# One exponential for two steps in the first application of a graph kernel

## The chip, the cores and the metric

The kernel runs on one core of a Trainium2 chip. The metric is the device time of one execution in microseconds (us). Engines are named as in the profile: PE is TensorE (matmul), PEld its weight loads, DVE is VectorE, ACT is ScalarE, POOL is GpSimd, SP is SyncE, which here only issues DMAs.

## The reference

Two graph layers over 4096 nodes with 256 features; adj is a 4096 x 4096 matrix of zeros and ones. The first layer builds attention weights for four heads of width 64 and applies them twice, with a small MLP behind each application. The change touches only the first application.

```
Xw = einsum('hnd,hde->hne', Xh, W)
f1, f2 = Xw . V[:, 0], Xw . V[:, 1]              # one number a node and head
sig = sigmoid(f1[:, :, None] + f2[:, None, :])
att = softmax(adj * sig where adj, over j)       # 4 heads x 4096 x 4096
Xa = einsum('hij,hjd->hid', att, Xw)             # first application
...                                              # batchnorm, MLP
Y = einsum('hij,hjd->hid', att, Yh)              # second application
...                                              # MLP, layernorm
out = x @ w0 + (A x) @ w1 + (A A x) @ w2 + (A A A x) @ w3   # second layer, A = adj
```

The sigmoid is computed as a tanh of half the argument, and exp(0.5 * tanh) replaces exp(sigmoid), since the constant factor drops out of the softmax.

## The kernel before

**Blocks and steps.** The first application runs in four blocks b = 0 to 3 (a half of the 4096 output nodes and one of two pairs of heads). A block has 8 iterations j of 4 steps t, so 32 steps; a step takes 128 source nodes against 2048 output nodes for two heads. Whatever belongs to a step sits in slot t of `ring`, four slots of two heads of 2048 f32 columns in each of 128 partitions. So a slot is used again four steps later.

**What a step is.** ScalarE (`scores`, L884) writes two tanh of 2048 columns into the slot (L905) and one exp of 4096 columns over both heads (`exps`, L878). The order written there is: tanh of head 0 of step t, then the exp of step t-1, then tanh of head 1 of step t. VectorE (`first`, L1296) copies 128 values (`keep_lhs`, L1160), then multiplies each head by the mask (`mask_scores`, L1150, L1158), 2048 columns each. TensorE (`step`, L640) makes the weighted sums in psA (L654) and the denominators in psB (L663), 16 matmuls each, and raises `contracted[t]`. SyncE writes the slots of odd t to memory (`spill`, L363, one DMA of 2 MB) for the second application, and loads masks of one byte an element into the two slots of `mask8` (t % 2).

**What ScalarE waits for.** Before the first tanh of step t: `contracted[t]` of the slot's use before; for odd t also `spilled[t]`; in block 0 also `values_ready` >= 4j + t - 2.

**Block 0** makes the inputs beside the attention. TensorE computes a tile of values with the f2 column in it after each step (`ahead`, L610; `value_tile`, L580; once in four steps also `chunk_f1`, L598, L606). VectorE copies it out after the masks of a step (`behind`, L1137, `kept_values`, L1123, L1120 and L1121). After the masks of step number s it copies out tile s + 3, and the tanh of step s needs tile s, so tanh s waits for the masks of step s - 3. VectorE also turns the f32 adjacency of the next step into bytes (`take_bytes`, L1283, L1294) ahead of each pair of masks; SyncE's `keep_bytes` (L366) loads 1 MB of it a step, stores the bytes, and spills the odd step before when t is even.

**Blocks 1 to 3.** SyncE follows `read_masks` (L425): in each step it waits for `masked[t]`, loads the next mask, spills if t is odd, and in blocks 2 and 3 serves `sum_stage` (L413). That one loads four quarters of the byte matrix at t == 0 (four DMAs of 256 KB), and VectorE (`sum_quarters`, L1261) adds three pairs of them at t == 1 and makes two more sums at t == 3, into `sums8`, of which the fifth is the same buffer as the first. The sums serve the second layer. In block 1 (28 times) and in the first step of four iterations of block 2, POOL issues `convert` (L1719), which turns 1 MB of f32 adjacency into bytes by DMA. In the first steps of a block VectorE also closes the block before (`end_parts`): `read_sums` after step 0, two reciprocals of 512 columns after steps 1 and 2, and copies, a product and statistics after steps 3 to 7. TensorE may begin the new block only after `read_sums` (`evacuated`).

Of the kernel before, what the change touches and what calls it, by code (L numbers as in the profile page):

```python
# [33 lines left out]
SPAN = 2048  # L34
# [45 lines left out]
def gnn_kernel(nc, xT, adjT, head_w, head_wT, v12, params, enc_wT, dec_wT, hop_w, out):  # L80
# [96 lines left out]
    spare = placer(mask_at)  # L177
    quarter_in = spare("quarter_in", [P, 4, STEPS * BANK], U8, 1)
    sums8 = [spare(f"sums8_{k}", [P, STEPS * BANK], U8, 1) for k in range(4)]
    sums8.append(sums8[0])  # L180
    prd = placer(early_hop)
    yT = prd("yT", [P, 2, PAIRS, CHUNK])
    products = [prd("products0", [P, CT, HOPS * F]), prd("products1", [P, CT, HOPS * F])]
# [2 lines left out]
    with ctx:  # L186
# [107 lines left out]
        def sums_before(o):  # L294
            return 16 * ITERS + START if o < SUMS - 1 else 0
# [38 lines left out]
        def _(sp):  # L334
# [25 lines left out]
            def load_mask(at, t, slot):  # L360
                sp.dma_start(mask8[:, slot].rearrange("p (h x) -> p h x", h=QUARTERS), at).then_inc(mask_in[t], 16)

            def spill(it, t):  # L363
                sp.dma_start(scores_dram[ds(it, 1), t // 2].rearrange("a p x -> p (a x)"),
                             ring[:, t].rearrange("p h i -> p (h i)")).then_inc(spilled[t], 16)

            def keep_bytes(j):

# [46 lines left out]
            def sum_stage(b, j, t):  # L415

                q = (b - PAIRS) * ITERS + j
                if t == 0:
                    if q:
                        store_sums(q - 1, (3, 4))  # L420
                    load_quarters(q)
                elif t == 2:
                    store_sums(q, (0, 2, 1))

            def read_masks(b, j, last):  # L425

                it = b * ITERS + j
                for t in range(STEPS):

                    ahead, then = t + 2 - STEPS * (t >= 2), j + (t >= 2)  # L430
                    half = b // PAIRS
                    if last and t >= 2:
                        half, then = (b + 1) // PAIRS, 0
                    sp.wait_ge(masked[t], 2 * it + 2)
                    if half < HALVES:
                        if half and isinstance(then, int) and then % 2 == 0 and ahead == 0:
                            sp.wait_ge(converted[then // 2], 16 * 2 * STEPS)
                        load_mask(adj8_step(half, then, ahead), ahead, t % 2)
                    if t % 2:
                        spill(it, t)  # L440
                    if b >= PAIRS:
                        sum_stage(b, j, t)

# [48 lines left out]
                             ).then_inc(inv_in, 16)  # L492

            for t in (1, 3):
                sp.wait_ge(spilled[t], 16 * APP + START)
                sp.wait_ge(masked[t], 2 * APP)
            for b in range(BLOCKS):
                second(b, 0)
# [362 lines left out]
        def _(act):  # L861
# [15 lines left out]

            def exps(use, t):  # L878

                both = ring[:, t].rearrange("p h i -> p (h i)")  # L880
                act.wait_ge(tanh_done[t], 2 * use + 2)
                act.activation(both, both, ACT.Exp, scale=0.5).then_inc(exp_done[t], 1)  # L882

            def scores(a, b, j, t):  # L884


                q, it = b % PAIRS, b * ITERS + j
                use = a * APP + it

                act.wait_ge(contracted[t], use + START)  # L890
                if t % 2:
                    act.wait_ge(spilled[t], 16 * it + START)
                initial = a == 0 and b == 0
                if initial:
                    act.wait_ge(values_ready, max(1, j * STEPS + t - 2))
                for hh in range(2):
                    f1 = f1_rows[:, q, hh]
                    if initial and j == 0 and t == 0:
                        act.wait_ge(f1_wide, hh + 1)
                        f1 = (psA, psB)[hh][:, :]  # L900
                    elif initial and j == 0 and t == 1:
                        act.wait_ge(f1_copied, hh + 1)
                    elif isinstance(j, int) and not initial:
                        act.wait_ge(f1_in[hh], 16 * (a * BLOCKS + b))
                    act.activation(ring[:, t, hh], f1, ACT.Tanh,  # L905
                                   bias=f2_half[:, ds(j * STEPS + t, 1), 2 * q + hh], scale=0.5
                                   ).then_inc(tanh_done[t], 1)
                    if a == 0 and hh == 0 and (b or t or not isinstance(j, int) or j):

                        exps(use if t else use - 1, (t - 1) % STEPS)  # L910
                if a == 1:
                    for hh in range(2):
                        act.wait_ge(tanh_done[t], 2 * use + hh + 1)
                        act.activation(ring[:, t, hh], ring[:, t, hh], ACT.Exp, scale=0.5).then_inc(exp_done[t], 1)  # L914
# [47 lines left out]
            for b in range(1, BLOCKS):  # L962
                for t in range(STEPS):
                    scores(0, b, 0, t)
                    if t == 1:
                        load_f1((b + 1) % BLOCKS)
                with act.Fori(1, ITERS) as j:
                    for t in range(STEPS):
                        scores(0, b, j, t)

            exps(APP - 1, STEPS - 1)


            for t in (0, 2):
# [7 lines left out]
                               ACT.Copy).then_inc(inv_copied, 1)  # L982
            act.wait_ge(weights_in, 3 * 16)
            act.wait_ge(coefficients_ready, 1)
            act.wait_ge(spilled[1], 16 * APP + START)
            mlp("enc", PARAMS.index("enc_mlp_b"))
            with act.Fori(0, CHUNKS // 2) as i:
                for c in range(2):
# [94 lines left out]
        def _(dve):  # L1083
# [66 lines left out]
            def mask_scores(a, use, t, m, heads=(0, 1)):  # L1150

                for hh in heads:

                    if a == 0:
                        dve.wait_ge(exp_done[t], use + 1)
                    else:
                        dve.wait_ge(exp_done[t], APP + 2 * (use - APP) + hh + 1)
                    dve.tensor_tensor(ring[:, t, hh], ring[:, t, hh], m, ALU.mult).then_inc(masked[t], 1)  # L1158

            def keep_lhs(use, t, j, q):  # L1160
# [100 lines left out]
            def sum_quarters(q, t):  # L1261

                a11, a12, a21, a22 = [quarter_in[:, k].bitcast(I32) for k in range(4)]
                to = [tile[:].bitcast(I32) for tile in sums8]
                if t == 1:
                    dve.wait_ge(quarters_read, 16 * ITERS + 16 * 4 * (q + 1))
                    for o in range(3):
                        dve.wait_ge(sums_stored[o], sums_before(o) + 16 * q)
                    if q:
                        dve.wait_ge(sums_stored[4], sums_before(4) + 16 * q)  # L1270
                    dve.tensor_tensor(to[0], a21, a22, ALU.add).then_inc(quarters_summed, 1)
                    dve.tensor_tensor(to[2], a11, a22, ALU.add).then_inc(quarters_summed, 1)
                    dve.tensor_tensor(to[1], a11, a12, ALU.add).then_inc(quarters_summed, 1)
                elif t == 3:
                    dve.wait_ge(sums_stored[3], sums_before(3) + 16 * q)
                    dve.wait_ge(sums_stored[0], sums_before(0) + 16 * (q + 1))
# [545 lines left out]
```

## Time and profile before

| | us |
|---|---|
| median of 3 runs (2330.47 to 2339.76) | 2337.45 |
| profiled execution | 2335.38 |
| its span | 2333.6 |
| first application, tanh L905 from 14.55 to the last exp at | 963.94 |
| PE busy over the span | 2077.7 (89%) |
| ACT busy over the span | 2011.9 (86%) |
| DVE busy over the span | 1540.0 (66%) |

About 2 us lie around the span. The shares of the whole span mix stages: the first application takes the first 965 us, the second ends at about 1560 us, and the rest is the second layer. A stage is read from windows of its own and from the order of work in it.

### The profile page before, as it was taken

How to read it: one execution, taken by the hardware profiler on the slowest of the kernel's cores; microseconds unless marked ns; L12 is line 12 of the kernel's file. 1: busy time of each engine (PE TensorE's matmuls, PEld its weight loads, DVE VectorE, ACT ScalarE, POOL GpSimd, SP SyncE). 2: the span in 40 equal slices, each digit the busy share in tenths (PEclk: the TensorE clock that was granted, in tenths of full speed). 3: DMA queues.
4: the chain of work that ended last, by engine and by line, in shares of the span. 5: the costliest groups of instructions: out<-in, count | busy, mean ns of one | idle time of the engine just before them, and what ended most of it. 6: DMA issues, size and time to landing. Idle time of an engine off the chain costs nothing.

```text
span 2333.6 us, 26347 instructions
## 1 busy us (share of the span) xinstructions
PE 2077.7 (89%) x9836; PEld 1030.0 (44%) x9836; DVE 1540.0 (66%) x1529; ACT 2011.9 (86%) x1103; POOL 101.0 (4%) x130
## 2 busy tenths in 40 slices
PE   6999887777878887789999999979999999999998
PEld 2333222222222222253333333334488888888886
DVE  6988866677778987786676767671245554544556
ACT  7999999999999999859999999944477767777777
POOL 0000010000000000000011110001100000000001
PEclk8999999999999999999999999989999999999999
DMA  7999899887768676628898988813355655464556
GB/s 261 356 344 333 265 208 223 202 271 252 266 261 315 254 267 261 253 88 321 329 356 328 352 330 310 333 50 127 122 176 144 185 158 146 146 205 140 145 172 192
DMA packets 211813, 551.25 MB, mean 236 GB/s; under 512 B 15728, under 2 KB 114416, under 8 KB 188816
## 3 DMA queue, kind: packets, MB, share of 16 engines
q1 hardware_dynamic: 181824, 494.01, 60.3%
q0 software_dynamic: 24192, 37.76, 8.2%
q10 hardware_dynamic: 5712, 18.35, 2.1%
q8 instruction: 53, 0.87, 0.2%
q14 instruction: 32, 0.26, 0.0%
HBM read 390.60 MB, written 193.00 MB: 250 GB/s over the span
## 4 chain that ended last, share of the span: by engine, by line
PE 42%; ACT 25%; issue 14%; DVE 11%; DMA 6%; SPq 1%; ACTq 0%; POOL 0%; DVEq 0%; POOLq 0%
PE psA L835 26%; ACT ring L905 12%; DVE ring L1158 8%; ACT ring L882 7%; ACT ring L914 5%; PE psA L654 5%; PE psB L791 5%; PE psB L663 2%; DMA quarter_in<-adj_scratch 2%; DMA scores_scratch<-ring 2%; PE psB L654 1%; PE psB L818 1%; PE psA L576 1%; DMA ring<-scores_scratch 1%; SPq L406 1%
## 5 line engine op out<-in xcount | busy, mean ns | idle before, releaser
L1158 DVE TENSOR_TENSOR ring<-ring,mask 128x2048 f32<-128x2048 f32 x384 | 862.3, 2286 | 302.0 <-ACT ring L914 148.8
L654 PE MATMUL psA<-ring,lhs 128*64 128x512 f32 x3072 | 725.6, 619 | 194.0 <-DVE ring L1158 176.0
L905 ACT ACTIVATE ring<-f_rows,f_half 128x2048 f32<-128x2048 f32 x382 | 743.1, 1989 | 19.2 <-DMA scores_scratch<-ring 8.6
L835 PE MATMUL psA<-adjr,right 128*128 128x512 f32 x2688 | 616.1, 390 | 1.8 <-issue 1.5
L1053 ACT ACTIVATE adjr<-adj 128x2048 fp32r<-128x2048 uint8 x252 | 465.7, 1911 | 152.6 <-PE psA L835 149.8
L835 PEld LDWEIGHTS psA<-adjr,right 128*128 128x128 f32 x2688 | 502.7, 188 | 106.4 <-issue 2.3
L654 PEld LDWEIGHTS psA<-ring,lhs 128*64 128x64 f32 x3072 | 237.9, 141 | 660.3 <-issue 594.6
L882 ACT ACTIVATE ring<-ring 128x4096 f32<-128x4096 f32 x128 | 461.1, 3602 | 0.0
L663 PE MATMUL psB<-ring,ones 128*32 128x512 f32 x2048 | 246.0, 598 | 0.0
L654 PE MATMUL psB<-ring,lhs 128*64 128x512 f32 x1024 | 228.0, 598 | 13.3 <-DVE ring L1158 10.4
L914 ACT ACTIVATE ring<-ring 128x2048 f32<-128x2048 f32 x128 | 236.5, 1896 | 0.0
L1563 DVE CAST adjr<-adj 128x2048 fp32r<-128x2048 uint8 x60 | 73.6, 1227 | 223.7 <-PE psA L835 195.8
L654 PEld LDWEIGHTS psB<-ring,lhs 128*64 128x64 f32 x1024 | 78.7, 137 | 162.6 <-issue 144.4
L663 PEld LDWEIGHTS psB<-ring,ones 128*32 128x32 f32 x2048 | 53.5, 109 | 181.6 <-issue 181.6
L791 PE MATMUL psB<-hopw,yT 128*128 128x512 f32 x256 | 112.3, 597 | 0.0
L1032 ACT ACTIVATE products<-psB,row_rstd 128x768 f32<-128x768 f32 x32 | 28.8, 900 | 69.7 <-PE psB L791 69.7
L1561 DVE TENSOR_SCALAR adjr<-adj 128x2048 fp32r<-128x2048 uint8 x24 | 29.4, 1227 | 87.6 <-PE psA L835 87.6
L1739 POOL DMA_DIRECT2D mask<-adj_scratch x64 | 48.7, 761 | 802.7 <-DVE ring L1158 415.9
L791 PEld LDWEIGHTS psB<-hopw,yT 128*128 128x128 f32 x256 | 48.6, 192 | 58.1 <-issue 58.1
L1166 DVE COPY lhs<-values 128x128 f32<-128x128 f32 (+1 forms) x256 | 50.7, 218 | 3.3 <-issue 2.4
L1722 POOL DMA_DIRECT2D adj_scratch<-in_adjT x32 | 23.6, 739 | 570.2 <-DVE ring L1158 570.2
L1489 DVE TENSOR_TENSOR yT<-yT,xTc 128x1024 f32<-128x1024 f32 x8 | 9.8, 1225 | 46.9 <-ACT yT L1020 46.8
(141 smaller groups left out, 1010.2 us busy)
## 6 DMA issues: line engine op xcount, KB each, us to landing
scores_scratch<-ring SPq DMA_DIRECT2D x64, 2048.0 KB, 8.4
ring<-scores_scratch SPq DMA_DIRECT2D x64, 2048.0 KB, 9.2
adj<-sums_scratch SPq DMA_DIRECT2D x240, 256.0 KB, 2.7
mask<-in_adjT SPq DMA_DIRECT2D x32, 1024.0 KB, 8.4
mask<-adj_scratch SPq DMA_DIRECT2D x96, 256.0 KB, 3.5
adj<-adj_scratch SPq DMA_DIRECT2D x96, 256.0 KB, 2.7
sums_scratch<-sums SPq DMA_DIRECT2D x80, 256.0 KB, 3.6
quarter_in<-adj_scratch SPq DMA_DIRECT2D x64, 256.0 KB, 4.9
```

Of the source, the lines that this page charges most:

```text
L654: mm = pe.matmul(acc[D * hh:D * hh + D, at], lhs[:, t, hh * D:(hh + 1) * D], ring[:, t, hh, at], start=first, stop=last, tile_position=(0, ...
L663: mm = pe.matmul(den[g:g + 32, k // 2 * BANK:(k // 2 + 1) * BANK], ones[:, 0:32], ring[:, t, hh, k * BANK:(k + 1) * BANK], start=first, st ...
L791: mm = pe.matmul(psB[:, at:at + BANK], yT[:, c, q, t * P:(t + 1) * P], hopw[:, q, half * BANK:(half + 1) * BANK], start=q == 0, stop=q == ...
L835: mm = pe.matmul(acc, w[:, g * STEPS + t, k], adjr[:, g, t], start=g + t + k == 0, stop=g == GROUPS - 1 and t == STEPS - 1 and k == 1)
L882: act.activation(both, both, ACT.Exp, scale=0.5).then_inc(exp_done[t], 1)
L905: act.activation(ring[:, t, hh], f1, ACT.Tanh, bias=f2_half[:, ds(j * STEPS + t, 1), 2 * q + hh], scale=0.5).then_inc(tanh_done[t], 1)
L914: act.activation(ring[:, t, hh], ring[:, t, hh], ACT.Exp, scale=0.5).then_inc(exp_done[t], 1)
L1053: act.activation(adjr[:, g].rearrange("p t x -> p (t x)"), adj8[g][:], ACT.Copy, bias=-1.0 if p in SHIFTED else 0.0).then_inc(cast_done[g], 1)
L1158: dve.tensor_tensor(ring[:, t, hh], ring[:, t, hh], m, ALU.mult).then_inc(masked[t], 1)
L1166: dve.tensor_copy(lhs[:, t:t + 1], values[:, ds(j * STEPS + t, 1), q * P:(q + 1) * P]).then_inc(lhs_ready[t], 1)
L1563: dve.tensor_copy(to, adj8[g][:]).then_inc(cast_done[g], 1)
L1739: pool.dma_start(mask8[:, t // 2].rearrange("p (h x) -> p h x", h=QUARTERS), at).then_inc(mask2_in[t // 2], 16)
```

## The change

ScalarE does the exponential of steps t-1 and t together, after the four tanh of both, in one instruction of 8192 columns (`exps`); VectorE waits for it with both steps (`exp_done[t | 1]`). Only the very last two steps of block 3 keep an exp each (`last_exps`). The spill of an odd step goes out as two DMAs of 1 MB, in blocks 1 to 3 the first as soon as head 0 is masked; in block 0 both after head 1. The three sums move from t == 1 to t == 2 and get a fifth buffer; their stores move from t == 2 to t == 3. The second application is the same but for the count in `exp_done`.

```diff
-    sums8.append(sums8[0])
+    sums8.append(att("sums8_4", [P, STEPS * BANK], U8, 1))
...
+            def spill(it, t, heads=(0, 1)):
+                for hh in heads:
+                    sp.dma_start(scores_dram[ds(it, 1), t // 2, :, hh * SPAN:(hh + 1) * SPAN].rearrange("a p x -> p (a x)"),
+                                 ring[:, t, hh]).then_inc(spilled[t], 16)
...
-                elif t == 2:
+                elif t == 3:
                     store_sums(q, (0, 2, 1))
...
+                    if t % 2:
+                        sp.wait_ge(masked[t], 2 * it + 1)
+                        spill(it, t, (0,))
                     sp.wait_ge(masked[t], 2 * it + 2)
...
                     if t % 2:
-                        spill(it, t)
+                        spill(it, t, (1,))
...
             def exps(use, t):
-                both = ring[:, t].rearrange("p h i -> p (h i)")
+                both = ring[:, t - 1:t + 1].rearrange("p t h i -> p (t h i)")
+                act.wait_ge(tanh_done[t - 1], 2 * use + 2)
                 act.wait_ge(tanh_done[t], 2 * use + 2)
                 act.activation(both, both, ACT.Exp, scale=0.5).then_inc(exp_done[t], 1)
...
-                    if a == 0 and hh == 0 and (b or t or not isinstance(j, int) or j):
-                        exps(use if t else use - 1, (t - 1) % STEPS)
+                    ending = a == 0 and b == BLOCKS - 1 and isinstance(j, int) and j == ITERS - 1
+                    if ending and t == STEPS - 1 and hh == 0:
+                        last_exps(use, t - 1)
+                    elif ending and t == STEPS - 1:
+                        last_exps(use, t)
+                    elif a == 0 and hh and t % 2:
+                        exps(use, t)
...
-                        dve.wait_ge(exp_done[t], use + 1)
+                        at_end = isinstance(use, int) and use == APP - 1 and t == STEPS - 1
+                        dve.wait_ge(exp_done[t | 1], use + 1 + at_end)
...
-                if t == 1:
+                if t == 2:
                     dve.wait_ge(quarters_read, 16 * ITERS + 16 * 4 * (q + 1))
```

On ScalarE, in block 0 from the first tanh of step 2 on, this stood before (contracted, spilled and tanh_done carry the slot's number; a tanh without a wait is that of head 1):

```order
L905 ACTIVATE ring<-f_rows,f_half 128x2048 [waits values_ready,contracted2]
L882 ACTIVATE ring<-ring 128x4096 [waits tanh_done1]
L905 ACTIVATE ring<-f_rows,f_half 128x2048
L905 ACTIVATE ring<-f_rows,f_half 128x2048 [waits values_ready,spilled3,contracted3]
L882 ACTIVATE ring<-ring 128x4096 [waits tanh_done2]
L905 ACTIVATE ring<-f_rows,f_half 128x2048
L905 ACTIVATE ring<-f_rows,f_half 128x2048 [waits values_ready,contracted0]
L882 ACTIVATE ring<-ring 128x4096 [waits tanh_done3]
L905 ACTIVATE ring<-f_rows,f_half 128x2048
L905 ACTIVATE ring<-f_rows,f_half 128x2048 [waits values_ready,spilled1,contracted1]
```

and this stands there now:

```order
L916 ACTIVATE ring<-f_rows,f_half 128x2048 [waits values_ready,contracted2]
L916 ACTIVATE ring<-f_rows,f_half 128x2048
L916 ACTIVATE ring<-f_rows,f_half 128x2048 [waits values_ready,spilled3,contracted3]
L916 ACTIVATE ring<-f_rows,f_half 128x2048
L887 ACTIVATE ring<-ring 128x8192 [waits tanh_done3,tanh_done2]
L916 ACTIVATE ring<-f_rows,f_half 128x2048 [waits values_ready,contracted0]
L916 ACTIVATE ring<-f_rows,f_half 128x2048
L916 ACTIVATE ring<-f_rows,f_half 128x2048 [waits values_ready,spilled1,contracted1]
L916 ACTIVATE ring<-f_rows,f_half 128x2048
L887 ACTIVATE ring<-ring 128x8192 [waits tanh_done1,tanh_done0]
```

The exp of a step stood between the two tanh of the next step; now four tanh run in a row, and the first wait behind an exp is that of the next even step, the second that of the next odd step.

On SyncE, one iteration of block 2 from its first mask load before:

```order
L361 DMA mask_80<-adj_scratch 128x4x512
L413 DMA sums_scratch<-sums_3_105 128x2048
L413 DMA sums_scratch<-sums_0_102 128x2048
L406 DMA quarter_in<-adj_scratch 128x2048 x4
L361 DMA mask_80<-adj_scratch 128x4x512
L364 DMA scores_scratch<-ring 128x4096
L361 DMA mask_80<-adj_scratch 128x4x512
L413 DMA sums_scratch<-sums_0_102 128x2048
L413 DMA sums_scratch<-sums_2_104 128x2048
L413 DMA sums_scratch<-sums_1_103 128x2048
```

and now:

```order
L361 DMA mask_80<-adj_scratch 128x4x512
L414 DMA sums_scratch<-sums_3_105 128x2048
L414 DMA sums_scratch<-sums_4_106 128x2048
L407 DMA quarter_in<-adj_scratch 128x2048 x4
L365 DMA scores_scratch<-ring 128x2048
L361 DMA mask_80<-adj_scratch 128x4x512
L365 DMA scores_scratch<-ring 128x2048
L361 DMA mask_80<-adj_scratch 128x4x512
L365 DMA scores_scratch<-ring 128x2048
L361 DMA mask_80<-adj_scratch 128x4x512
L365 DMA scores_scratch<-ring 128x2048
L414 DMA sums_scratch<-sums_0_102 128x2048
L414 DMA sums_scratch<-sums_2_104 128x2048
L414 DMA sums_scratch<-sums_1_103 128x2048
```

The quarters, still loaded at t == 0, now stand ahead of the first half of the spill of step 1, each spill has a mask load between its halves, and the three stores of sums come after the second spill.

## Rows read from the trace of the kernel before

**Rows 1.** Windows: length, busy PE, PEld, DVE, ACT, POOL, granted clock, DMA share, GB/s.

```profile
120.00:180.00 60.00, 54.16 (x312) 19.15 (x312) 52.17 (x51) 60.00 (x26) 0.00 (x0) 1.00 0.98 342
300.00:360.00 60.00, 48.09 (x256) 13.56 (x252) 40.39 (x29) 58.87 (x26) 5.70 (x8) 0.91 0.92 210
```

**Rows 2.** Timeline, late in block 2: start us, us, engine, line, operation.

```profile
698.02 3.60 ACT L882 ACTIVATE ring<-ring 128x4096 f32<-128x4096 f32 x1
701.53 3.88 ACT L905 ACTIVATE ring<-f_rows,f_half 128x2048 f32<-128x2048 f32 x2
705.31 3.60 ACT L882 ACTIVATE ring<-ring 128x4096 f32<-128x4096 f32 x1
```

**Rows 3.** Waits of ScalarE from 20 to 965 us: total, times, longest.

```profile
ACT ring L905 <- DMA scores_scratch<-ring: 8.6, 8, 2.3
ACT ring L905 <- PE psB L663: 2.7, 2, 1.8
ACT ring L905 <- issue: 1.9, 2, 1.5
```

**Rows 4.** Timeline, end of the first application, ScalarE.

```profile
958.30 1.99 ACT L905 ACTIVATE ring<-f_rows,f_half 128x2048 f32<-128x2048 f32 x1
960.32 3.62 ACT L882 ACTIVATE ring<-ring 128x4096 f32<-128x4096 f32 x1
```

**Rows 5.** Page, costliest groups: exp of 2048 columns.

```profile
L914 ACT ACTIVATE ring<-ring 128x2048 f32<-128x2048 f32 x128 | 236.5, 1896 | 0.0
```

**Rows 6.** Timeline of one step in block 0, all engines.

```profile
152.28 3.60 ACT L882 ACTIVATE ring<-ring 128x4096 f32<-128x4096 f32 x1
...
155.99 4.50 DVE L1158 TENSOR_TENSOR ring<-ring,mask 128x2048 f32<-128x2048 f32 x2 [1.13 <-ACT ring L882]
...
156.92 1.92 PE L663 MATMUL psB<-ring,ones 128*32 128x512 f32 x16
...
158.77 1.98 PE L606 MATMUL psB<-cin,wv_cols 128*128 128x512 f32 x4
...
160.59 0.61 PE L584 MATMUL psB<-w_aug,cin 128*128 128x130 f32 x4
...
161.13 3.65 PE L654 MATMUL psA<-ring,lhs 128*64 128x512 f32 x16
161.24 0.42 DVE L1120 COPY values<-psB 128x256 f32<-128x256 f32 x1 [0.76 <-PE psB L584]
161.58 0.15 DVE L1121 COPY f_half<-psB 128x4 f32<-128x4 f32 x1
...
162.38 1.22 DVE L1294 CAST mask<-mask 128x2048 uint8<-128x2048 f32 x1
```

**Rows 7.** Timeline at the start: head 0 of step 1.

```profile
18.96 2.00 ACT L905 ACTIVATE ring<-f_rows,f_half 128x2048 f32<-128x2048 f32 x1 [0.58 <-DVE f_rows L1316]
```

**Rows 8.** Timeline at the seam between blocks 1 and 2.

```profile
499.92 2.28 DVE L1219 COPY hT<-psA 128x2048 f32<-128x2048 f32 x1
...
502.12 1.21 DVE L1220 TENSOR_SCALAR inv_den<-psB 128x1024 f32<-128x1024 f32 x1
...
503.39 6.53 PE L654 MATMUL psA<-ring,lhs 128*64 128x512 f32 x16 [5.03 <-DVE inv_den L1220]
...
507.92 3.35 DVE L1226 RECIPROCAL inv_den<-inv_den 128x512 f32<-128x512 f32 x1
```

**Rows 9.** Page, DMA issues of the whole run: the spill.

```profile
scores_scratch<-ring SPq DMA_DIRECT2D x64, 2048.0 KB, 8.4
```

**Rows 10.** Timeline in block 1: a tanh that waited, a slow contraction.

```profile
328.78 2.00 ACT L905 ACTIVATE ring<-f_rows,f_half 128x2048 f32<-128x2048 f32 x1 [1.13 <-DMA scores_scratch<-ring]
...
339.03 5.09 PE L654 MATMUL psA<-ring,lhs 128*64 128x512 f32 x16 [3.02 <-DVE ring L1158]
```

**Rows 11.** DMA issues from 300 to 400 us (block 1): KB each, us to landing.

```profile
scores_scratch<-ring SPq DMA_DIRECT2D x7, 2048.0 KB, 11.2
```

**Rows 12.** Waits of VectorE from 485 to 735 us.

```profile
DVE sums L1271 <- DMA quarter_in<-adj_scratch: 23.6, 8, 7.8
```

More of the change, by code:

```diff
@@ L361, in load_mask @@
                 sp.dma_start(mask8[:, slot].rearrange("p (h x) -> p h x", h=QUARTERS), at).then_inc(mask_in[t], 16)
-            def spill(it, t):
-                sp.dma_start(scores_dram[ds(it, 1), t // 2].rearrange("a p x -> p (a x)"),
-                             ring[:, t].rearrange("p h i -> p (h i)")).then_inc(spilled[t], 16)
+            def spill(it, t, heads=(0, 1)):
+                for hh in heads:
+                    sp.dma_start(scores_dram[ds(it, 1), t // 2, :, hh * SPAN:(hh + 1) * SPAN].rearrange("a p x -> p (a x)"),
+                                 ring[:, t, hh]).then_inc(spilled[t], 16)
             def keep_bytes(j):
@@ L494, in _ @@
             for t in (1, 3):
-                sp.wait_ge(spilled[t], 16 * APP + START)
+                sp.wait_ge(spilled[t], 2 * 16 * APP + START)
                 sp.wait_ge(masked[t], 2 * APP)
@@ L878, in exps, with last_exps @@
             def exps(use, t):
+                both = ring[:, t - 1:t + 1].rearrange("p t h i -> p (t h i)")
+                act.wait_ge(tanh_done[t - 1], 2 * use + 2)
+                act.wait_ge(tanh_done[t], 2 * use + 2)
+                act.activation(both, both, ACT.Exp, scale=0.5).then_inc(exp_done[t], 1)
+            def last_exps(use, t):
                 both = ring[:, t].rearrange("p h i -> p (h i)")
                 act.wait_ge(tanh_done[t], 2 * use + 2)
-                act.activation(both, both, ACT.Exp, scale=0.5).then_inc(exp_done[t], 1)
+                act.activation(both, both, ACT.Exp, scale=0.5).then_inc(exp_done[STEPS - 1], 1)
             def scores(a, b, j, t):
@@ L891, in scores @@
                 if t % 2:
-                    act.wait_ge(spilled[t], 16 * it + START)
+                    act.wait_ge(spilled[t], 2 * 16 * it + START)
                 initial = a == 0 and b == 0
@@ L966, in _ @@
                         load_f1((b + 1) % BLOCKS)
-                with act.Fori(1, ITERS) as j:
+                with act.Fori(1, ITERS - 1) as j:
                     for t in range(STEPS):
                         scores(0, b, j, t)
-            exps(APP - 1, STEPS - 1)
+                for t in range(STEPS):
+                    scores(0, b, ITERS - 1, t)
             for t in (0, 2):
@@ L984, in _ @@
             act.wait_ge(coefficients_ready, 1)
-            act.wait_ge(spilled[1], 16 * APP + START)
+            act.wait_ge(spilled[1], 2 * 16 * APP + START)
             mlp("enc", PARAMS.index("enc_mlp_b"))
@@ L1154, in mask_scores @@
                     if a == 0:
-                        dve.wait_ge(exp_done[t], use + 1)
+                        at_end = isinstance(use, int) and use == APP - 1 and t == STEPS - 1
+                        dve.wait_ge(exp_done[t | 1], use + 1 + at_end)
                     else:
-                        dve.wait_ge(exp_done[t], APP + 2 * (use - APP) + hh + 1)
+                        dve.wait_ge(exp_done[t], 2 * (use - APP) + hh + 1)
                     dve.tensor_tensor(ring[:, t, hh], ring[:, t, hh], m, ALU.mult).then_inc(masked[t], 1)
@@ L1268, in sum_quarters @@
                         dve.wait_ge(sums_stored[o], sums_before(o) + 16 * q)
-                    if q:
-                        dve.wait_ge(sums_stored[4], sums_before(4) + 16 * q)
                     dve.tensor_tensor(to[0], a21, a22, ALU.add).then_inc(quarters_summed, 1)
@@ L1274, in sum_quarters @@
                 elif t == 3:
-                    dve.wait_ge(sums_stored[3], sums_before(3) + 16 * q)
-                    dve.wait_ge(sums_stored[0], sums_before(0) + 16 * (q + 1))
+                    for o in (3, 4):
+                        dve.wait_ge(sums_stored[o], sums_before(o) + 16 * q)
                     dve.tensor_scalar(to[3], a22, ONE_OF_EACH, None, ALU.bitwise_xor)
```

## The prediction, made before the run

> **What bounds the kernel now.** I read the windows first, then the order of work inside a step, then the waits. In the first application ScalarE is the bound: in block 0 it is busy 60.00 of 60 us, with the DMA engines at 0.98; in block 1 58.87 of 60, with DMA at 0.92 [rows 1]. Nothing in this stage can gain more than ScalarE gains, and whatever makes ScalarE wait is lost, since the MLP can only begin when the stage is over. ScalarE's steady cycle [rows 2]: from the start of an exp to the next tanh 3.51 us, two tanh in 3.78 (1.89 each), so 7.29 a step and 14.58 a pair of steps. Between 20 and 965 us it waits 8.6 + 2.7 + 1.9 = 13.2 us in all, mostly for a spill [rows 3]. So the questions are what the long exp saves, and what comes late when two steps reach VectorE at once.
>
> Below, E is the end of a pair's exp, e and o are its even and odd step; times behind E are us after it. The profiled execution (2335.4 us) is the base of the sum; it is 2 us under the median.
>
> **1. The exp itself: +2 us (-6 to +2).** An exp of 4096 columns takes 3.60 us [rows 2], one of 2048 takes 1.896 [rows 5]: 1.706 for 2048 columns, so 3.41 for 4096 and 7.0 for a whole exp of 8192. Start to start it costs 3.51 [rows 2], only 0.10 above its columns. A merged pair saves that 0.10 once. But its exp now stands right behind the tanh it reads. Before, a tanh of another step stood between, except once, at the end: there the exp starts 2.02 us after its tanh, not 1.89 [rows 4], so 0.13 lost. Net +0.03 a pair, 63 pairs, +2. If that 0.13 is no price of the dependence, the gain is 6.
> The Trainium skill (VectorE: DVE Perf Modes, the section on the TRN2 errata) charges each ScalarE instruction from SBUF 224 cycles at 1.2 GHz, which a large tile pays once; by that 64 fewer instructions would give 64 x 0.187 = 12 us, an estimate. It speaks for the change, and the sum would be 14 us lower. The trace disagrees from start to start: 3.51 less 3.41.
>
> **2. Block 0: +24.5 us (16 to 31).** The tanh of step s waits for the masks of step s - 3 and the copies behind them. Before, three tanh and an exp stood between the exp of s - 3 and tanh s: 3 x 1.89 + 3.51 - 0.1 (a start overlaps the end before it) = 9.1 us. Now, for odd s, step s - 3 is the e of the pair whose exp just ended, and only the two tanh of step s - 1 lie between: tanh s could start at 3.78 - 0.09 = 3.7. VectorE starts the masks 0.11 behind an exp and takes 4.50 (exp ends at 155.88, masks from 155.99), then copies values and f2 (0.42 and 0.15) until 0.5 later [rows 6]. Ready at 5.1: 1.4 us lost in each pair whose step o is 7 to 31, 13 pairs, 18.2 us. The first pairs lose more. TensorE starts at the slower clock, a first contraction takes 6.5 + 1.9 us (as after the pause at a seam [rows 8]; 1.92 and 1.98 for denominators and f1, 0.61 for a tile [rows 6]). Exp 0-1 ends at 29.9 (tanh of step 1 from 18.96 [rows 7], then 1.89 + 2.02 + 7.0). Masks 0 to 34.5; TensorE step 0 to 42.9, f1 and tile 4 to 45.5; tanh 4 waits from 44.4 to 46.2, 1.8. Step 1 to 51.1, f1 and tile 5 to 53.7, copied 54.4; tanh 5 could start at 50.0, 4.5 lost. Together 6.3. The pair lasts 16.0 us then, and its spill (issued about 11.4, after the f32-to-byte cast of 1.22 between the masks [rows 6], landing 8.4 later [rows 9]) is in by 19.8 to 20.8, when tanh o is due at 21.1: hidden, by little.
>
> **3. Block 1: +10 us (0 to 26).** Tanh of the next o is due 18.3 behind E (14.6 + 3.7). Masks of e end 4.6, of o 9.2. TensorE does e, then o: 3.65 + 1.92 = 5.57 each [rows 6], o contracted at 15.8 at full clock. But it now idles 3.5 us in one piece a pair; after 3.02 us idle a contraction took 5.09 and not 3.65, after 5.03 it took 6.53 [rows 8, 10]. That puts o at 17.3 to 18.7: just about hidden. The spill: a full DMA share moves 342/0.98 = 349 GB/s [rows 1], so 2 MB are 6.0 us, 1 MB 3.0, 256 KB 0.75; with 8.4 us to landing [rows 9] 2.4 is latency. A converted tile, an estimate: DMA is busy 0.92 of 14.58 = 13.4 a pair, less 6.0 and two masks of 0.75, over two: 2.95. Before, spill after a mask load and a convert: 4.9 + 2.4 + 0.75 + 2.95 + 6.0 = 17.0 behind its exp, and 5.3 + 11.2 = 16.5 by the median landing [rows 11]; due 16.4: it fits the waits that are there (1.13 us [rows 10]). Now: 4.7 + 2.4 + 0.75 + 2.95 + 3.0 + 0.75 + 3.0 = 17.6, or 20.5 if the convert of o is served beside it. Against 18.3 that is 0 to 2.2 a pair; I take 0.8, since the second convert comes last, for the 12 pairs with two converts. Splitting the spill buys back the 4.6 us that VectorE's queue costs; it doesn't add room.
>
> **4. The seams: +14.4 us (8 to 20).** At the first pair of blocks 1 to 3 VectorE does masks 0 (to 4.6), then the copy of sums and `inv_den`, 2.2 + 1.2 us [rows 8], to 8.0, and TensorE may start. Masks 1 end 12.6. TensorE: step 0 at the lower level of its clock, 1.2 GHz (as after the 5.03 us pause in [rows 8]), 8.1 + 6.5 + 1.9 = 16.5, step 1 to 22.1; due 18.3: 3.8 lost, three times. The reciprocals (3.35, [rows 8]) push masks 2 and 3 back, and with the products the next pair's step 1 is spilled 1.5 late in blocks 2 and 3. 3 x 3.8 + 2 x 1.5.
>
> **5. Blocks 2 and 3: +18 us (0 to 27).** SyncE issues stores of two sums and four quarters after masks 0, ahead of spill 1: 4.7 + 2.4 + 0.75 + 1.5 + 3.0 + 3.0 + 0.75 + 3.0 = 19.1 against 18.3. I take 0.5 of the 0.8 for 12 pairs, and 3 for the four with a convert (2.95 more). Pairs 2-3 have three sums (2 us) between the masks, but no quarters: spill in by about 18.
>
> **6. The tail: +2 (0 to 4).** TensorE enters the last two steps 1.9 us later (two contractions in a row end at 15.8; one step's masks behind the last pair's end at 13.9).
>
> **7. Waits that go: -13.2 (-13 to -10).** The waits of [rows 3] are replaced by those above. From 485 to 735 us VectorE waited 23.6 us at t == 1 for quarters [rows 12], the longest 7.8; a step later they have landed, and this cause of ScalarE's waits in block 2 is gone. All 13.2 are taken off.
>
> Sum: 2335.4 + 2 + 24.5 + 10 + 14.4 + 18 + 2 - 13.2 = 2393.1 us. The second application and the second layer don't change.
>
> **Rivals.** (a) *Nothing measurable*: spills and seams are hidden. Then 2335.4 + 2 + 18 (block 0) + 4 - 13.2 = 2346. For it: spill and slot come within 1 us of their due times, and all service times are means. Against: the arithmetic of block 0 has no DMA in it. (b) *Faster*: VectorE's masks never come last. It needs the copy of values to be in time (ready by 3.7 where I have 5.1) and the dependence to be free: 2335.4 - 6 - 13.2 = 2316, and the point that decides is tanh o in block 0. By the page's charge it would be 2311 or so. (c) *Far slower*: TensorE's pause of 3.5 us keeps it at the lower clock at the start of every pair; o is contracted at 18.7 + 0.1, 0.5 late in 46 pairs, +23, and the DMA queue serves both converts ahead of the spill, 2.2 in place of 0.8, +17: 2433. For it: [rows 8, 10]. Against: a wait lengthens the cycle and so gives DMA and TensorE room.
>
> **Numbers.** Forecast 2393, chance 0.77 for slower by 10 to 95 us around it; (a) 0.11, (b) 0.06, (c) 0.06. The range 2345 to 2430 takes in the forecast's bounds but for their far joint ends (all lows 2341, all highs 2439), and (a). A measurement here tells 0.5%, 11.7 us, from no change: faster 0.06, same 0.11, slower 0.83.
>
> **What would show it.** Tanh to tanh 1.89, tanh to exp 2.02, exp of 8192 about 7.01 us (1). In block 0 ScalarE idle 1.4 us before each tanh of odd steps, released by the copy of f2, windows busy near 0.91 (2). In blocks 1 to 3 waits for the spill of 0 to 3 us at odd steps (3, 5), and one of 4 us for a contraction at each seam (4). No wait of VectorE for quarters (7). I am wrong if ScalarE shows no idle time before odd steps in block 0, or if the waits of blocks 1 to 3 are each above 3 us.

## The result and the profile after

| | before | changed |
|---|---|---|
| median, us | 2335.53 (2330.47 to 2339.76, 4 runs) | 2409.8 (2407.08 to 2411.72, 4 runs) |
| ratio, 95% interval | | 1.0315 (1.0299 to 1.0331) |
| span of the profiled execution | 2333.6 | 2405.4 |
| ACT busy, DVE busy, PE busy | 2011.9, 1540.0, 2077.7 | 2016.3, 1537.3, 2108.7 |

The changed kernel is 74 us slower; 2393 was forecast, in a range of 2345 to 2430. In the profiled executions the difference is 71.8 us, and all of it lies in the first application: the MLP behind it starts at 1059.79 and not at 987.09.

The page's costliest groups on ScalarE and the contraction. The tanh stood idle 19.2 us before, now 81.0; an exp of 8192 columns takes 7034 ns; a matmul of the contraction takes 643 ns on average where it took 619. The line of the kernel before stands first.

```profile
L905 ACT ACTIVATE ring<-f_rows,f_half 128x2048 f32<-128x2048 f32 x382 | 743.1, 1989 | 19.2 <-DMA scores_scratch<-ring 8.6
```

```profile
L658 PE MATMUL psA<-ring,lhs 128*64 128x512 f32 x3072 | 759.3, 643 | 235.8 <-DVE ring L1174 212.5
L916 ACT ACTIVATE ring<-f_rows,f_half 128x2048 f32<-128x2048 f32 x382 | 740.1, 1989 | 81.0 <-DMA scores_scratch<-ring 33.8
...
L887 ACT ACTIVATE ring<-ring 128x8192 f32<-128x8192 f32 x63 | 443.1, 7034 | 6.0
```

The waits of ScalarE by stretch (us in total, times, longest), block 0 first, where none of these existed; they answer to [rows 3].

```profile
ACT ring L916 <- DVE f_half L1136: 23.1, 15, 3.9
```

Block 1:

```profile
ACT ring L916 <- DMA scores_scratch<-ring: 10.2, 8, 2.7
ACT ring L916 <- issue: 5.8, 2, 3.6
```

Blocks 2 and 3:

```profile
ACT ring L916 <- DMA scores_scratch<-ring: 23.6, 12, 4.4
ACT ring L916 <- issue: 11.8, 6, 4.8
```

That is 74.5 us in place of 13.2: 23.1 in block 0, 16.0 in block 1, 35.4 in blocks 2 and 3. "issue" means that the profile names no releaser; what it is at the seams comes out below.

A steady pair in block 0, all engines' timeline. The exp of one pair ends at 193.67; the masks of its even step run to 198.28, the f2 copy to 198.67, and only then, at 198.79, the tanh of the odd step that had been due 1.33 us before. It is the step that [rows 6] led to.

```profile
186.64 7.03 ACT L887 ACTIVATE ring<-ring 128x8192 f32<-128x8192 f32 x1
...
193.58 3.88 ACT L916 ACTIVATE ring<-f_rows,f_half 128x2048 f32<-128x2048 f32 x2
193.78 4.50 DVE L1174 TENSOR_TENSOR ring<-ring,mask 128x2048 f32<-128x2048 f32 x2 [3.30 <-ACT ring L887]
...
198.42 5.35 PE L658 MATMUL psA<-ring,lhs 128*64 128x512 f32 x16 [3.31 <-DVE ring L1174]
198.52 0.15 DVE L1136 COPY f_half<-psB 128x4 f32<-128x4 f32 x1
...
198.79 3.90 ACT L916 ACTIVATE ring<-f_rows,f_half 128x2048 f32<-128x2048 f32 x2 [1.33 <-DVE f_half L1136]
...
202.78 7.04 ACT L887 ACTIVATE ring<-ring 128x8192 f32<-128x8192 f32 x1
```

From exp to exp 16.14 us, in place of 14.58 [rows 2]. Where a pair waits for nothing, the timeline of ScalarE shows this:

```profile
702.85 7.04 ACT L887 ACTIVATE ring<-ring 128x8192 f32<-128x8192 f32 x1
709.79 7.66 ACT L916 ACTIVATE ring<-f_rows,f_half 128x2048 f32<-128x2048 f32 x4
717.55 7.04 ACT L887 ACTIVATE ring<-ring 128x8192 f32<-128x8192 f32 x1
```

From exp to exp 14.70 us: 6.94 to the next tanh, and 7.76 for four tanh and the step to the exp. Three times 1.89 of it lie between tanh, so 2.09 from the last tanh to the exp, not the 2.02 of [rows 4]. In the pairs with one wait the cycle net of the wait is 14.81. The 0.11 more is the overlap of neighbours: a tanh that needn't wait starts 0.10 before the end of the one ahead of it (709.79, where the exp from 702.85 lasts until 709.89), and the profile counts a wait only from that end. So a wait delays ScalarE by its length and 0.11. In the kernel before it was the same: 7.29 from exp to exp without a wait, 7.40 net of it with one.

### The profile page after: what moved, and what is told of

Read it like the earlier page. It is cut to its first block, busy times and chain, and to the rows that moved or that the text cites. A ratio compares the mean times of both kernels' runs of the same rounds, so it can differ in the third digit from the quotient of the medians.

```text
span 2405.4 us, 26395 instructions
## 1 busy us (share of the span) xinstructions
PE 2108.7 (88%) x9836; PEld 1034.1 (43%) x9836; DVE 1537.3 (64%) x1529; ACT 2016.3 (84%) x1040; POOL 101.0 (4%) x130
## 4 chain that ended last, share of the span: by engine, by line
PE 37%; ACT 28%; issue 13%; DVE 12%; DMA 8%; SPq 1%; ACTq 0%; DVEq 0%; POOL 0%; POOLq 0%
PE psA L839 25%; ACT ring L916 12%; ACT ring L887 10%; DVE ring L1174 9%; DMA scores_scratch<-ring 8%; ACT ring L929 5%; PE psB L795 5%; PE psA L658 3%; PE psB L667 1%; PE psB L658 1%; PE psB L822 1%; PE psA L580 1%; DMA ring<-scores_scratch 1%; DVE inv_den L1242 0%; SPq L361 0%
## 5 line engine op out<-in xcount | busy, mean ns | idle before, releaser
L658 PE MATMUL psA<-ring,lhs 128*64 128x512 f32 x3072 | 759.3, 643 | 235.8 <-DVE ring L1174 212.5
L916 ACT ACTIVATE ring<-f_rows,f_half 128x2048 f32<-128x2048 f32 x382 | 740.1, 1989 | 81.0 <-DMA scores_scratch<-ring 33.8
L887 ACT ACTIVATE ring<-ring 128x8192 f32<-128x8192 f32 x63 | 443.1, 7034 | 6.0
L1736 POOL DMA_DIRECT2D adj_scratch<-in_adjT x32 | 23.6, 739 | 624.7 <-DVE ring L1174 624.7
```

Of the source, the lines that this page charges most:

```text
L658: mm = pe.matmul(acc[D * hh:D * hh + D, at], lhs[:, t, hh * D:(hh + 1) * D], ring[:, t, hh, at], start=first, stop=last, tile_position=(0, ...
L916: act.activation(ring[:, t, hh], f1, ACT.Tanh, bias=f2_half[:, ds(j * STEPS + t, 1), 2 * q + hh], scale=0.5).then_inc(tanh_done[t], 1)
```

## The experiments

Each ratio is against runs of the kernel before on the same chip, with its 95% interval. In the diffs a line that is only "..." marks what is left out.

### All but the pairing, in three kernels

The kernel before with the moved sums alone (`sums_only`), with the split spill alone (`halves_only`), and with both (`sums_halves`), every step keeping its own exp. The two edits are those of the change's diff, for `sum_quarters`, `sum_stage` and `sums8`, and for `spill` and `read_masks`.

> The kernel before (single exps, whole spills) with only the sums moved to t == 2, their stores to t == 3, and the fifth buffer. Theory: VectorE's 23.6 us of waiting for quarters in block 2 vanish, and with them the waits of ScalarE in block 2 other than the one at the seam (4.3 + 2.7 us), so about 7 us less than before, ratio 0.997. Rival: those waits came from the DMA load itself, and the sums' place changes nothing: ratio 1.000.

> The kernel before with only the spill split in two halves. Theory: the first half leaves 2.3 us earlier, so of the 8.6 us that ScalarE waits for spills about half goes: 4 us less, ratio 0.998. Rival: the landing is set by the bytes behind other transfers in the queue, and the extra issue costs SyncE 0.5 us: ratio 1.000 with the same waits.

> The kernel before with the sums moved and the spill in halves, but every step its own exp: all of the change but the pairing. Theory: both gains add up to 10 to 13 us, since ScalarE has 13.2 us of waits to lose: about 2324, ratio 0.995. Rival (pairing is not what costs): the time is over 2380 here too, from the halves or the moved sums.

Measured: `sums_only` 2330.04 us, ratio 0.9978 (0.9967 to 0.9989); `halves_only` 2333.23, 0.9984 (0.9974 to 0.9994); `sums_halves` 2326.54, 0.9961 (0.9947 to 0.9976). VectorE's waits from 485 to 735 us no longer hold one for quarters, where [rows 12] had 23.6 us. In `sums_halves` ScalarE waits for one spill only:

```profile
ACT ring L909 <- DMA scores_scratch<-ring: 2.1, 1, 2.1
```

So everything in the change except the pairing gains, 9 us (0.4%) together, a little less than the 10 to 13 expected. This version is the fastest of all that ran. Pairing alone costs 2409.8 - 2326.5 = 83 us.

### Pairing in block 0 only, and in blocks 1 to 3 only

```diff
+def PAIRED(b):
+    return b in (0,)            # the complement: (1, 2, 3)
...
+                    elif a == 0 and PAIRED(b):
+                        if hh and t % 2:
+                            exps(use, t)
+                    elif a == 0 and hh == 0 and not opening:
+                        single_exp(use if t else use - 1, (t - 1) % STEPS)
```

> All of the change, but only block 0 pairs its exps; blocks 1 to 3 keep one exp a step. Theory (each block pays for itself): the 2326.5 us of the kernel with single exps, moved sums and halves, plus 23.1 us of waits for the f2 copy, plus 15 pairs with 0.2 us of slower cycle: 2353, ratio 1.0075. Rival (a late block 0 is caught up later, since blocks 1 to 3 have waits that shrink): below 2335.

> The complement: block 0 keeps one exp a step, blocks 1 to 3 pair. Theory: 2410 less 23.1 and 3 us: 2384, ratio 1.0205, with the waits for spills and at the seams as in the changed kernel (34 and 17 us). Rival: the waits of blocks 1 to 3 are an echo of block 0's lateness and shrink too: below 2370.

Measured: block 0 only 2353.06 us, 1.0071 (1.0054 to 1.0088), the expected 2353; blocks 1 to 3 only 2374.47, 1.0166 (1.0149 to 1.0183), against 2384. Over `sums_halves` that is 26.5 and 48 us, together 74.5 of the 83. The lateness of block 0 isn't made up later. The other 9 us come only when both are there, and the waits show where most of them are: ScalarE waits 44 us at L926 in blocks 1 to 3 of the complement, where the changed kernel waits 51. Why they are fewer behind an unpaired block 0 wasn't tried; the DMA queue is fed in another phase there, which is a guess.

```profile
ACT ring L926 <- DMA scores_scratch<-ring: 29.6, 21, 5.0
...
ACT ring L926 <- issue: 11.5, 7, 3.7
...
ACT ring L926 <- PE psB L671: 2.8, 3, 1.9
```

### The price of standing behind one's own tanh

```diff
-                    elif a == 0 and hh and t % 2:
-                        exps(use, t)
+                    elif a == 0 and hh == 0 and t % 2 == 0 and not (b == 0 and t == 0 and isinstance(j, int) and j == 0):
+                        exps(use if t else use - 1, (t - 1) % STEPS)
```

> The changed kernel with the exp of a pair put behind the first tanh of the next pair instead of right behind its own last tanh. Theory (0.2 us a pair is the price of standing behind its own tanh): the cycle net of waits falls from 14.70 to 14.81 us to 14.45 to 14.50. But everything due after the exp is due 1.9 us sooner: block 0 waits 3.2 and not 1.33 a pair, and most odd steps of blocks 1 to 3 wait 1 to 2 us longer: 2450 to 2500 in all. Rival (the price is the instruction of 8192 columns itself): the net cycle stays 14.70.

Measured: 2768.59 us, 1.1851 (1.1827 to 1.1875). A pair in block 0 of its timeline:

```profile
162.01 7.01 ACT L887 ACTIVATE ring<-ring 128x8192 f32<-128x8192 f32 x1
...
168.93 1.99 ACT L916 ACTIVATE ring<-f_rows,f_half 128x2048 f32<-128x2048 f32 x1
...
174.14 3.90 ACT L916 ACTIVATE ring<-f_rows,f_half 128x2048 f32<-128x2048 f32 x2 [3.22 <-DVE f_half L1136]
...
182.04 2.00 ACT L916 ACTIVATE ring<-f_rows,f_half 128x2048 f32<-128x2048 f32 x1 [4.00 <-DVE f_half L1136]
...
183.94 7.01 ACT L887 ACTIVATE ring<-ring 128x8192 f32<-128x8192 f32 x1
```

From exp to exp 21.93, of it two waits, 3.22 and 4.00: 14.71 net. In blocks 1 to 3, with one wait a pair, 14.60 net. The changed kernel has 14.81 with one and 14.70 with none, so with 0.11 for each wait this order would run at 14.49 without any. The theory holds for that part: the merge saves 14.58 - 14.49 = 0.09, and standing behind one's own tanh costs 14.70 - 14.49 = 0.21. It shows in the rows too: 1.90 from tanh to exp here, 2.09 in the changed kernel; 7.01 for the exp here, 7.03 there.

The total was far off what I expected (2450 to 2500), and the waits say why:

```profile
ACT ring L916 <- PE psB L667: 326.0, 48, 10.2
ACT ring L916 <- DVE f_half L1136: 116.9, 28, 9.8
```

The tanh ahead of a pair's exp writes the slot that the pair before has just had its exp in. TensorE must first be done with it, 12 us behind that exp, and the exp of the present pair stands in the queue behind that wait, 48 times. I had counted two deadlines moved by 1.9 us, and not that the exp itself now stood behind one of them.

### TensorE kept busy between pairs

```diff
                         for t in range(STEPS):
                             step(use + j, t, a, acc, False, False)
+                            if a == 0 and t % 2:
+                                for _ in range(5):
+                                    pe.matmul(psB[:, 3 * BANK:4 * BANK], ones[:], ones[:].unsqueeze(1).to_broadcast([P, 4, P]), start=True, stop=True)
```

> The changed kernel with five extra matmuls of 128x512 on constants (into a bank that nothing reads then) behind each odd step, in iterations 1 to 6 of blocks 1 to 3, so that TensorE's pause between two pairs is about 1 us and not 3.5. The output is unchanged. Theory (the spill is what comes last): contractions of even steps fall from 5.35 us to 3.65, and the time doesn't move by more than 4 us: 2406 to 2412. Rival (c) of the prediction (the slow start of TensorE makes odd steps late): the time falls by 10 us or more.

Measured: 2406.8 us, 1.0303 (1.0285 to 1.032), 3 us less than the changed kernel, with overlapping intervals. The contraction of an even step in the changed kernel, after a pause, and in this one, after the extra matmuls (L728):

```profile
714.53 5.03 PE L658 MATMUL psA<-ring,lhs 128*64 128x512 f32 x16 [3.38 <-DVE ring L1174]
```

```profile
708.99 4.56 PE L728 MATMUL psB<-ones 128*128 128x512 f32 x10
...
713.48 3.65 PE L658 MATMUL psA<-ring,lhs 128*64 128x512 f32 x16
```

The granted clock is 0.71 from 714.5 to 719.5 us in the changed kernel, and 1.00 from 690 to 720 here; over the span its mean rose from 0.954 to 0.974. This even contraction is 1.4 us shorter, and the time hardly moved, as expected (2406 to 2412). Only iterations 1 to 6 of blocks 1 to 3 had the extra matmuls. The slower clock (the lower of its two levels after a pause) is there in the changed kernel and isn't what comes last. Rival (c) of the prediction falls.

### What the waits at the seams are

The first iteration of each of blocks 1 to 3 has one wait, of 3.61, 3.58 and 4.77 us. It isn't where the prediction put it. At the seam of blocks 1 and 2 in the changed kernel the timeline shows ScalarE's own DMAs (ACTq), two f1 rows of 1 MB, and SyncE's second half of the spill of slot 3:

```profile
536.19 7.04 ACT L887 ACTIVATE ring<-ring 128x8192 f32<-128x8192 f32 x1
536.21 1.75 ACTq L879 DMA_DIRECT2D f_rows<-f_scratch  x2
...
537.09 1.36 SPq L365 DMA_DIRECT2D scores_scratch<-ring  x1
...
541.27 1.92 PE L667 MATMUL psB<-ring,ones 128*32 128x512 f32 x16
...
543.13 3.88 ACT L916 ACTIVATE ring<-f_rows,f_half 128x2048 f32<-128x2048 f32 x2
...
550.59 3.90 ACT L916 ACTIVATE ring<-f_rows,f_half 128x2048 f32<-128x2048 f32 x2 [3.58 <-issue]
...
554.58 7.03 ACT L887 ACTIVATE ring<-ring 128x8192 f32<-128x8192 f32 x1
...
569.27 7.03 ACT L887 ACTIVATE ring<-ring 128x8192 f32<-128x8192 f32 x1
```

The tanh at 550.59 is that of step 3, head 0. TensorE is done with slot 3 at 543.19, so it is no contraction. The spill issued from 537.09 on took 13.4 us to land:

```profile
f_rows<-f_scratch ACTq DMA_DIRECT2D x2, 1024.0 KB, 9.9
scores_scratch<-ring SPq DMA_DIRECT2D x1, 1024.0 KB, 13.4
```

That gives 550.5. Between the exps at 554.58 and 569.27, where my 3.8 us should have been, there is no wait. The experiment moved the load of the f1 rows:

```diff
                 for t in range(STEPS):
                     scores(0, b, 0, t)
-                    if t == 1:
+                    if t == 2:
                         load_f1((b + 1) % BLOCKS)
```

> The changed kernel with the load of the next block's f1 rows (2 MB, issued by ScalarE once a block) behind the tanh of step 2 instead of behind the exp of steps 0 and 1. In the changed kernel it goes out 2 us ahead of the spill of slot 3, and tanh 3 of each block's first iteration waits 3.6, 3.6 and 4.8 us. Theory (this wait is the spill queued behind the f1 rows): the three waits vanish, the next wait at slot 1 may grow by 1 to 3 us, since the rows now go ahead of its spill: in all 0 to 8 us less, 2402 to 2410. Rival (as the prediction had it: TensorE's late start behind the reading of the sums makes a contraction late): the three waits stay at 3.6 to 4.8.

Measured: 2400.55 us, 1.0277 (1.0251 to 1.0303), a little below the 2402 to 2410 expected, in executions from 2396.55 to 2407.48. At the first seam the rows now went out behind the spill, and the wait there is gone; the next one, at slot 1, is 2.95. At the other two the expectation failed: the waits stayed, 3.39 and 3.88. The rows were still issued early, while ScalarE worked on what is written ahead of them: at the second seam (533.79) within the issue of the spill's second half, which lasts from 533.05 to 534.59, and at the third ahead of it (791.92 against 792.99). The first seam, the second, and the third:

```profile
284.33 0.98 SPq L365 DMA_DIRECT2D scores_scratch<-ring  x2
...
286.71 1.63 ACTq L879 DMA_DIRECT2D f_rows<-f_scratch  x2
```

```profile
533.05 1.54 SPq L365 DMA_DIRECT2D scores_scratch<-ring  x1
533.22 7.03 ACT L887 ACTIVATE ring<-ring 128x8192 f32<-128x8192 f32 x1
...
533.79 0.99 ACTq L879 DMA_DIRECT2D f_rows<-f_scratch  x2
...
547.42 3.90 ACT L916 ACTIVATE ring<-f_rows,f_half 128x2048 f32<-128x2048 f32 x2 [3.39 <-issue]
```

```profile
791.92 1.29 ACTq L879 DMA_DIRECT2D f_rows<-f_scratch  x2
...
792.99 0.58 SPq L365 DMA_DIRECT2D scores_scratch<-ring  x1
...
804.74 2.00 ACT L916 ACTIVATE ring<-f_rows,f_half 128x2048 f32<-128x2048 f32 x1 [3.88 <-issue]
```

At the second seam the second half of the spill took long to land:

```profile
scores_scratch<-ring SPq DMA_DIRECT2D x1, 1024.0 KB, 14.3
```

533.1 + 14.3 = 547.4, the start of that tanh. So the edit took effect at one seam of three, and there the wait went; where the rows were in the queue ahead of the spill's second half, or together with it, the wait stayed. The seam wait is the spill behind or beside the f1 rows.

### Block 0 with the copy ahead of the second mask

```diff
+                if b == 0 and t % 2 == 0:
+                    tile = (j + 1) * CT + t - 1
+                    mask_scores(0, use, t, mask8[:, t % 2], (0,))
+                    if tile >= CT and tile < NT:
+                        kept_values(tile)
+                    mask_scores(0, use, t, mask8[:, t % 2], (1,))
```

and in `ahead` of TensorE the value tile stands before `chunk_f1`.

> The changed kernel, in block 0 with the copy of values and f2 of even steps between the two masks instead of behind them, and TensorE's value tile ahead of the f1 matmul. Theory (tanh of odd steps waits for that copy behind 4.5 us of masks): the f2 copy ends 2.2 us sooner, at 2.9 behind the exp where 3.7 is wanted, and the waits of 1.33 us vanish; the 4 us at the start stay in part: 18 to 21 us less, about 2390, ratio 1.0235. Rival (the spill of block 0, which was hidden, comes up instead): less than 8 us gained, with waits for the spill in block 0.

Measured: 2401.12 us, 1.0278 (1.0261 to 1.0295). Waits of ScalarE in block 0:

```profile
ACT ring L916 <- DMA scores_scratch<-ring: 8.4, 9, 1.7
ACT ring L916 <- DVE f_half L1136: 6.1, 4, 2.2
```

The wait for the copy fell from 23.1 us to 6.1, as the theory has it, and 8.4 us for the spill came up in its place, as the rival has it. The gain is 8.7 us, near the rival's 8 and less than half of the 18 to 21 that I expected. Behind the wait for the copy stood the spill: nine waits of 0.9 us on average, where those for the copy had been 1.33.

### The quarters behind the spill

```diff
                     if q:
                         store_sums(q - 1, (3, 4))
-                    load_quarters(q)
+                elif t == 1:
+                    load_quarters(q)
```

> The changed kernel with the four quarters (1 MB) loaded behind the spill of step 1 instead of ahead of it. Theory (in blocks 2 and 3 tanh 1 waits for a spill that stands behind 1 MB of quarters): of the 23.6 us of waits for spills in blocks 2 and 3 at least half goes; VectorE may now wait up to 2 us for quarters at t == 2, hidden: 10 to 18 us less, 2392 to 2400. Rival (the spill is late because it is issued late, whatever stands ahead): within 4 us of 2410.

Measured: 2397.29 us, 1.0266 (1.0249 to 1.0283), 12.5 us less. Waits in blocks 2 and 3:

```profile
ACT ring L917 <- DMA scores_scratch<-ring: 5.6, 6, 3.0
...
ACT ring L917 <- PE psB L668: 3.1, 1, 3.1
```

23.6 us of waits for spills became 5.6, and with those of the other two kinds 35.4 became 18.1; in block 1, which loads no quarters, nothing was gained (16.0 and 17.1). VectorE waits 9.4 us for quarters now, in three places. The last of them, 4.7 us in the last iteration, by its place comes out at the end of the stage, where ScalarE waits 5.2 us for the reciprocals and not 1.7. So the time falls by less than the waits.

### Light conversions

```diff
-                pool.dma_start(adj8_step(1, tile // STEPS, t), adjT[NT + tile].rearrange("p (h x) -> p h x", h=QUARTERS)
+                pool.dma_start(adj8_step(1, tile // STEPS, t), adj8_step(0, tile // STEPS, t)
...
+            for t in range(STEPS):
+                pool.wait_ge(adj8_out[t], 16 * ITERS + START)
```

The second half of the byte matrix is left out here: a copy of the first stands in its place, and POOL waits until the first is stored. The results are not the reference's.

> The changed kernel with POOL's conversions (1 MB of f32 read, 256 KB of bytes written each) replaced by copies of the bytes of the first half (256 KB read and written), so that the second half of the byte matrix is a copy of the first and the results are not the reference's; everything else is the same. Theory (in block 1, and at t == 1 in the first iterations of block 2, the spill shares the DMA engines with them): the 10.2 us of waits for spills in block 1 fall under 2 us and those of 2.6 to 4.4 us in block 2 to under 2 us: 14 to 20 us less, 2390 to 2396. Rival (spills are late by their issue alone): the waits in block 1 stay within 3 us of 10.2.

Measured: 2385.15 us, 1.022 (1.0202 to 1.0237), 25 us less, where 14 to 20 were expected. Block 1:

```profile
ACT ring L916 <- issue: 3.6, 1, 3.6
ACT ring L916 <- DMA scores_scratch<-ring: 1.5, 1, 1.5
```

The DMA share from 300 to 360 us fell from 0.88 to 0.56, the waits for spills in block 1 from 10.2 us to 1.5, and the "issue" of 2.18 us at 501.79 is gone with them. The waits at 601.89, 635.45 and 668.83 of the changed kernel, 4.38, 4.05 and 3.87, are 1.47, 0.74 and 1.70 here; the one at 582.70, 2.61, stays, at 2.64. The wait at the seam (3.60, "issue") stays too, as it should if it is the f1 rows'.

## Why the prediction was right, and where it missed

The forecast, its sign and its range held, by 2393 against 2409.8. Term by term, from the waits and the cycle of the profiled executions. The prediction counts lateness from when a tanh could start, 0.1 before the end of the one ahead (its 3.7 is 3.78 - 0.09), so each wait stands here with its 0.11:

| step | forecast, us | measured, us |
|---|---|---|
| 1 the exp itself | +2 (-6 to +2) | +7.6 |
| 2 block 0 | +24.5 | 23.1 + 15 x 0.11 = +24.8 |
| 3 block 1, spills | +10 | 12.4 + 9 x 0.11 = +13.4 |
| 4 seams, first wait | +11.4 | 12.0 + 3 x 0.11 = +12.3 |
| 4 seams, late spill in blocks 2 and 3 | +3 | 5.8 + 2 x 0.11 = +6.0 |
| 5 blocks 2 and 3, other waits | +18 | 21.2 + 14 x 0.11 = +22.8 |
| 6 tail | +2 | +1.4 |
| 7 waits that go | -13.2 | -(13.2 + 12 x 0.11) = -14.5 |

The measured column adds up to 73.8, against 71.8 between the spans; the other 2 us are not accounted for.

**Step 1 missed, outside its bounds.** The 0.10 of the merge was right (0.09 by `pair_late`). The price of the dependence was taken as 0.13, from the one place of the trace where an exp stood behind its own tanh; for the instruction of 8192 columns behind two steps it is 0.21, and the cycle is 14.70, not 14.61. Over 63 pairs that is 63 x 0.12 = 7.6 us where the sum has 2.

**Step 2 held** in mechanism, place and size: 1.33 a pair where 1.4 was forecast, two waits of 0.24 and 3.92 at the start for 1.8 and 4.5, and block 0 alone costs 26.5 us by itself. That its spill was "hidden, by little" `pair_values_early` bore out: with the copy out of the way it came up.

**Step 3 held** in mechanism, and was 3 us too small. Waits of 0.3 to 2.7 us, 0 to 2.2 forecast; with light conversions 10.2 us of them become 1.5. What the trace calls "issue" at 501.79 (2.18 us) belongs to them by its place, at an odd step of block 1, and by its going with them; its releaser isn't shown.

**Step 4 was wrong in its mechanism**, although its 3.8 us a seam came out. The rule that TensorE starts late behind `read_sums` is true (at 551.21, 8.0 us behind the exp's end, and its first contraction took 6.47 us), but ScalarE had lost 3.6 us already at the step before, to the spill of slot 3, and no later tanh of the first two iterations there waited for a contraction. I had looked at the f1 rows as a transfer that must arrive, and not as 2 MB in front of another. The agreement of the sizes is chance. The step's second part, the spill that VectorE makes late when it closes a block, is there, but at step 3 and not at step 1 of the second iteration, and larger: 2.61 us at 582.70 and 3.19 at 841.91 for 1.5 each. The contraction isn't far behind there: it came last at the same place in `pair_quarters_later` (3.14 us in block 2) and in `pair_light_convert` (3.20 in block 3).

**Step 5 was too small**: 22.8 us for 18. It gave four pairs with conversions 3 us each; three of them lose 4.38, 4.05 and 3.87 and the first none. The pairs without conversions lose up to 1.7 each, for the 0.5 forecast. That the quarters ahead of the spill do it is shown by moving them: the three become less than 1 us.

**Step 7 held**: the moved sums take away the wait for quarters, and by themselves they gain 5 to 6 us. The sum of all highs is 2435 by the prediction's own bounds, and not 2439.

Of the rivals, (a) had spills and seams hidden, and ScalarE waits 51.4 us for them in blocks 1 to 3. (b) needed tanh o in time at 3.7; it came at 5.1. The rule on the fixed cost that a large tile pays once (the Trainium skill, VectorE: DVE Perf Modes, the section on the TRN2 errata) would have given 12 us; start to start the merge gave 0.09 x 63 = 5.7, and the dependence took back more than twice that. (c) fell with `pair_busy_pe`.

## What to carry to other kernels

When two pieces of work are merged on the engine that is the bound, the consumers get them in one lump: work out for each later instruction of that engine how long behind the merged one its inputs come, step by step, and put every transfer in the queue ahead of them into the sum. Fewer instructions help only if each still has something independent between it and its input. Parts of a change that are cover for its main part (here the moved sums and the split spill) are worth trying without it.

## What the hardware showed that I had not expected

An activation behind its own input started 2.09 us after it and not 1.89 to 1.90: 0.1 behind its end, where neighbours without that tie overlap by 0.1. ScalarE's queue issued a DMA while the engine was still 7 us from the end of the instruction ahead of it: at 533.79, in the middle of the exp that began at 533.22, although the tanh written ahead of the DMA ran only at 540.15. And halves of a spill buy less than their earlier start: with the spill whole again (`pair_whole`),

> The changed kernel with the spill of an odd step whole again, after both heads are masked. Theory: the spill then starts 1.5 to 2.7 us later behind the pair's exp, and since it is what ScalarE waits for at odd steps in blocks 1 to 3, some 40 pairs wait about 1 us longer: 2440 to 2460, ratio 1.045 to 1.053. Rival: the landing is set by the bytes queued (3 pieces or 2 the same) and the halves buy nothing: 1.0315.

the kernel took 2416.52 us, 1.0343 (1.0319 to 1.0367), 7 us more than the changed kernel, with intervals that overlap a little, and not the 30 or more that I expected. Its edit undoes `spill(it, t, (0,))` and `(1,)` to one `spill(it, t)` behind both masks. Its waits for spills sum to 42.2 us, those of the changed kernel to 33.8:

```profile
ACT ring L912 <- DMA scores_scratch<-ring: 42.2, 23, 6.1
```

In this kernel it gained more to move or lighten what stands ahead of or beside the spills (12.5 and 25 us) than to issue their first halves sooner (7 us).
